# A four-layer graph network on one core: the copy of x in pieces on SyncE, and full-precision window sums in the out stage

### Which function is being tuned?

```python
h = jnp.maximum(_layernorm(x, axis=-1), 0.0)
# layer 0, the edge network: summed by row = src
msg = jnp.concatenate([h[row], h[col], edge_attr], axis=-1)
x = x + segment_sum(relu(msg @ W1 + b1) @ W2 + b2, row)
...   # layer 1: weighted sums; layer 2: normalised sums, 128 -> 512 -> 128
h = jnp.maximum(_layernorm(x, axis=-1), 0.0)
# layer 3, the out stage
x = x + relu(segment_sum(h[src], dst) @ W + b)
```

### What was edited?

The one copy on ScalarE's queue goes. SyncE copies x to x1 in 64 pieces of 1,600 rows (0.8 MB), eight with each of the first eight turns of its loads; at most four are under way. What waited for the copy waits for the pieces. In the out stage rows are no longer split: ScalarE writes them once, in full, and TensorE sums them with `sumsT`, as in stage x2.

```diff
+            def copy_piece(k):
+                if k >= 4:
+                    sp.wait_ge(x1_copied[k % 4], 16 * (k // 4))
+                lo = PIECE * min(k, 62) + (N - 62 * PIECE) // 2 * max(k - 62, 0)
+                hi = lo + (PIECE if k < 62 else (N - 62 * PIECE) // 2)
+                sp.dma_start(x1[lo:hi, :].rearrange("(a r) f -> a (r f)", r=10), x[lo:hi, :].rearrange("(a r) f -> a (r f)", r=10)).then_inc(x1_copied[k % 4], 16)
             def near_loads(at):
+                c = at(0).n if at(0) and at(0).i is None else PIECES
+                pieces = [k for k in range(8 * c, 8 * c + 8) if k < PIECES]
                 if at(0):
                     load_near(at(0))
+                for k in pieces[0:3]:
+                    copy_piece(k)
                 if at(1):
                     load_attributes(at(1))
+                for k in pieces[3:6]:
+                    copy_piece(k)
                 if at(3):
                     load_idx_row(mlp, src_pad, at(3))
+                for k in pieces[6:8]:
+                    copy_piece(k)
...
-            act.dma_start(x1[0:N, :].rearrange("(a r) f -> a (r f)", a=4000), x.rearrange("(a r) f -> a (r f)", a=4000)).then_inc(x1_set, 16)
...
                     one_hot(w_out, two)
-                    dve.wait_ge(gra.xn_ready, two.n + 1)
-                    V.tensor_tensor(low[:, two.slot(), 0:TILES, :].bitcast(F32R), xn2(two)[:, 0:TILES, :],
-                                    high[:, two.slot(), 0:TILES, :], ALU.subtract).then_inc(out_split, 1)
...
-                    for s in range(TILES):
-                        if s == 0:
-                            act.wait_ge(gra.norm_ready, at(1).n + 1)
-                        for to in (high[:, at(1).slot(), s, :].bitcast(F32R), xn2(at(1))[:, s, :]):
-                            ins = S.activation(to, rows4(at(1))[:, s, :], ACT.Relu, bias=nmr[:, at(1).slot(), s:s + 1],
-                                               scale=rstd[:, at(1).slot(), s:s + 1])
-                    ins.then_inc(gra.xn_ready, 1)
+                    normalise(gra, at(1), TILES, ACT.Relu, xn2(at(1)), rows4(at(1)))
...
-                    pe.wait_ge(out_split, t.n + 1)
-                    wait_past(pe, w_out.sums_out, t.n - 1)
-                    for s, part_of in by_reach():
-                        for part in (low, high):
-                            ins = T.matmul(part_of(bank[t.slot()][:, :]), part[:, t.slot(), s, :].bitcast(F32R), part_of(eq[:, t.slot(), s, :]).bitcast(F32R),
-                                           start=(s == 1 and part is low), stop=(s == 2 and part is high))
-                    ins.then_inc(gra.summed, 1)
+                    pe.wait_ge(gra.eq_ready, t.n + 1)
+                    pe.wait_ge(gra.xn_ready, t.n + 1)
+                    sumsT(w_out, t, xn2(t)).then_inc(gra.summed, 1)
```

More of the change, by code:

```diff
@@ L35 @@
 RING = 8
+PIECE = 1600
+PIECES = 64
+assert 0 < N - 62 * PIECE <= 2 * PIECE and (N - 62 * PIECE) % 20 == 0
 ROW_BLOCKS = 4
@@ L318, in build @@
         node_stored = [sem(f"node_stored{u}") for u in range(4)]
+        x1_copied = node_loaded
+        X1_COPIED = 16 * (PIECES // 4)
         class Flow:
@@ L323, in __init__ @@
                 self.loads, self.stores = 16 * loads, 16 * stores
-                self.loads_before = after.loads_before + after.loads * NODE_TURNS // 4 if after else 0
+                self.loads_before = after.loads_before + after.loads * NODE_TURNS // 4 if after else X1_COPIED
                 self.stores_before = after.stores_before + after.stores * NODE_TURNS // 4 if after else 0
@@ L378, in build @@
         split_ready = sem("gcn_rows_split")
-        out_split = sem("out_rows_split")
         own_added = sem("x3_own_rows_added")
@@ L567, in load_near, with near_network @@
                                  x[bass.ds(firsts[s], NEAR), :].rearrange("(p j) f -> p (j f)", j=CHUNKS)).then_inc(near_in[t.slot()], 16)
+            def copy_piece(k):
[4 more added lines that the diff above has]
+                sp.dma_start(x1[lo:hi, :].rearrange("(a r) f -> a (r f)", r=10), x[lo:hi, :].rearrange("(a r) f -> a (r f)", r=10)).then_inc(x1_copied[k % 4], 16)
             def near_loads(at):
+                c = at(0).n if at(0) and at(0).i is None else PIECES
+                pieces = [k for k in range(8 * c, 8 * c + 8) if k < PIECES]
                 if at(0):
                     load_near(at(0))
+                for k in pieces[0:3]:
+                    copy_piece(k)
                 if at(1):
                     load_attributes(at(1))
+                for k in pieces[3:6]:
+                    copy_piece(k)
                 if at(3):
                     load_idx_row(mlp, src_pad, at(3))
+                for k in pieces[6:8]:
+                    copy_piece(k)
+            def near_network():
+                run(sp, Part(EDGE_TURNS, 3, near_loads), oldest=10)
             def mlp_loads(at):
@@ L584, in batched_loads @@
             def batched_loads():
+                for k in range(PIECES):
+                    copy_piece(k)
                 run(sp, Part(EDGE_TURNS - 1, 1, mlp_loads))
@@ L587, in batched_loads @@
                 load_idx_row(mlp, src_pad, Turn(None, EDGE_TURNS - 1))
-            edge_network(sp, lambda: run(sp, Part(EDGE_TURNS, 3, near_loads)), batched_loads)
+            edge_network(sp, near_network, batched_loads)
             def set_targets():
@@ L649, in x1_whole @@
             def x1_whole():
-                sp.wait_ge(x1_set, 112)
+                sp.wait_ge(x1_set, 96)
+                for u in range(4):
+                    sp.wait_ge(x1_copied[u], X1_COPIED)
                 sp.wait_ge(mlp.scattered, 64 * EDGE_TURNS)
@@ L746, in near_step @@
                             if old.first():
-                                gate((x1_set, 112))
+                                gate((x1_set, 96))
+                                for u in range(4):
+                                    gate((x1_copied[u], X1_COPIED))
                         gate((mlp.scattered, 64 * old.n + 32 * b))
@@ L754, in near_step @@
                     gather_window_blocks((new.n - 2) // 3, (new.n - 2) % 3)
-            step, lag = edge_step(mlp, x, 8, mlp.xn_ready, x1, mout, 5, [(x1_set, 112)])
+            step, lag = edge_step(mlp, x, 8, mlp.xn_ready, x1, mout, 5, [(x1_set, 96)] + [(x1_copied[u], X1_COPIED) for u in range(4)])
             edge_network(pool, lambda: run(pool, Part(EDGE_TURNS, RING, near_step), unroll=RING), lambda: run(pool, Part(EDGE_TURNS, lag, step)))
```

### What does the profiler show before the change?

The page is one execution under the profiler, slowest core; times in us unless marked ns, Lnnn a source line. Parts: engine busy times, 40 slices in busy tenths (PEclk is TensorE's granted clock), DMA queues, the critical chain, the costliest instruction groups (busy, mean ns, idle before and its releaser), DMA issues.

```text
span 5869.4 us, 119386 instructions
## 1 busy us (share of the span) xinstructions
PE 4985.1 (85%) x30754; PEld 3923.1 (67%) x30754; DVE 3932.0 (67%) x15299; ACT 2762.6 (47%) x7059; POOL 3390.4 (58%) x3207
## 2 busy tenths in 40 slices
PE   0699999999588888879999999999977777566666
PEld 0467767776467777767777777777777777555555
DVE  1365666556389999985555555555557778788888
ACT  0355555555289999981111111111123333388887
POOL 0677777777555555543333333333257777677776
PEclk9999999999799999999999999999989999899999
DMA  9666666666356666654343433444357777666666
GB/s 324 174 145 141 146 144 143 144 146 144 64 172 193 193 190 193 192 186 123 117 119 116 120 117 118 119 117 120 109 177 247 241 242 249 203 186 188 187 188 177
DMA packets 608213, 970.66 MB, mean 165 GB/s; under 512 B 157339, under 2 KB 260885, under 8 KB 607295
## 3 DMA queue, kind: packets, MB, share of 16 engines
q1 hardware_dynamic: 461156, 711.08, 38.4%
q0 software_dynamic: 145792, 206.63, 17.2%
q10 hardware_dynamic: 1147, 51.78, 2.6%
HBM read 683.58 MB, written 336.72 MB: 174 GB/s over the span
## 4 chain that ended last, share of the span: by engine, by line
PE 54%; DVE 15%; issue 12%; POOL 8%; DMA 6%; SPq 3%; ACT 2%; DVEq 1%; POOLq 0%; ACTq 0%
PE bank L1863 12%; PE bank L1868 12%; POOL rows L772 8%; PE bank_pair L1765 5%; PE bank L1774 3%; PE bank L1772 3%; PE bank_pair L1953 3%; DMA rows<-z,wgidx 3%; PE bank L1803 3%; PE bank L1773 3%; PE bank_pair L1792 3%; SPq L516 2%; DVE nstats L963 2%; DVE nt L1321 2%; DVE stats L963 2%
## 5 line engine op out<-in xcount | busy, mean ns | idle before, releaser
L772 POOL DMA_INDIRECT rows<-x,wgidx x1176 | 1131.1, 962 | 631.5 <-ACT xn L1453 303.0
L772 POOL DMA_INDIRECT rows<-h,wgidx x588 | 555.4, 944 | 1077.8 <-DVE wgidx L1277 916.7
L1561 ACT ACTIVATE nhid<-bank,gb 128x512 f32<-128x512 f32 x392 | 269.4, 687 | 1381.9 <-PE bank L1868 1381.9
L1290 DVE TENSOR_SCALAR eq<-node_no,win_key 128x352 fp32r<-128x352 f32 (+2 forms) x2352 | 757.8, 378 | 22.4 <-PE bank_pair L1934 19.2
L1934 PE MATMUL bank_pair<-rows,eq 128*128 128x128 f32 x4704 | 592.8, 287 | 207.5 <-DMA rows<-z,wgidx 122.5
L772 POOL DMA_INDIRECT rows<-z,wgidx x588 | 609.9, 1037 | 239.2 <-issue 162.4
L1863 PE MATMUL bank<-gw,nhid 128*128 128x128 f32 x6272 | 736.2, 276 | 1.8 <-issue 1.8
L1934 PEld LDWEIGHTS bank_pair<-rows,eq 128*128 128x128 f32 x4704 | 565.8, 200 | 234.6 <-issue 234.3
L1863 PEld LDWEIGHTS bank<-gw,nhid 128*128 128x128 f32 x6272 | 716.0, 192 | 3.4 <-issue 3.4
L1868 PE MATMUL bank<-nT,gw 128*128 128x512 f32 x1568 | 707.1, 594 | 0.0
L741 POOL DMA_INDIRECT rows<-in_x_dram,gidx x392 | 396.7, 1012 | 279.4 <-DVE gidx L1038 160.3
(11 more groups left out here) (205 smaller groups left out, 10704.2 us busy)
## 6 DMA issues: line engine op xcount, KB each, us to landing
na<-x SPq DMA_DIRECT2D x392, 256.0 KB
x<-nt SPq DMA_DIRECT2D x196, 256.0 KB
h<-no SPq DMA_DIRECT2D x196, 256.0 KB
na<-h SPq DMA_DIRECT2D x196, 256.0 KB
nb<-dinv_rows SPq DMA_DIRECT2D x196, 256.0 KB
z<-no SPq DMA_DIRECT2D x196, 256.0 KB
na<-z SPq DMA_DIRECT2D x196, 256.0 KB
nb<-x SPq DMA_DIRECT2D x196, 256.0 KB
```

The source lines that it names most:

```text
L772: pool.indirect_dma_start(rows4(t)[:, s, :], None, of, bass.IndirectOffsetOnAxis(ap=wgidx[:, t.slot(4), s:s + 1], axis=0))\
L1290: ins = V.tensor_scalar(reached(eq[:, t.slot(), s, :], s).bitcast(F32R), reached(node_no[:, :], s), win(win_key, t)[:, s:s + 1], None, ALU ...
L1561: S.activation(nhid[:, c, :], bank[1 + c][:, :], ACT.Relu, bias=gb1[:, c:c + 1]).then_inc(ghid_act, 1)
```

### How fast was the old version?

| | before |
|---|---|
| time, median of three runs | 5872.88 us |
| profiled execution: its time, its span | 5871.11 us, 5869.4 us |
| busy: TensorE, VectorE, GpSimd, ScalarE | 85%, 67%, 58%, 47% |
| queue q10, which holds the copy of x | 51.78 MB, 2.6% of 16 engines' span |
| edge network, first product of a turn (L1765), in the chain | turn 0 at 194.05 us, turn 5 at 253.88, turn 8 at 294.92, then every 13.68 us |
| L1909, full-precision sums of stage x2 (bank<-eq,xw) | 412.1 us for 1,176 records |
| L1895 and L1898, TensorE's other products of the out stage, 5100 to 5700 us | 66.7 and 172.0 us |

### Did it help?

The edit saved 0.63% of the run time.

The kernel with the change took 5817.53 us, the median of 20 runs (5807.19 to 5891.7), against 5876.44 us before (20 runs, 5863.38 to 5880.65). The ratio is 0.9937, with a 95% interval of 0.9908 to 0.9966: faster by some 0.6%. The runs of before lie within 18 us of each other. Those of the change form two groups: 13 lie between 5807.19 and 5820.46 us, and seven between 5876.66 and 5891.7 us, no faster than before. TensorE's mean granted clock doesn't part the groups: 0.971 to 0.974 in the lower, 0.970 to 0.974 in the upper. The profiled execution (5810.26 us, span 5808.5 us) belongs to the lower group.

What follows compares the result with a forecast made beforehand. Transfers were to bind the first eight turns, then TensorE at 13.68 us a turn, and GpSimd's gathers the out stage. The sum was 5873 - 29 (start) - 15 (out stage) = 5829 us, range 5780 to 5872.

Steps and rivals of the forecast that it cites:

- the main mechanism: At the start, constants and first loads no longer wait behind the 51.2 MB copy; first load at about 45 us, before 185.69.
- the start: Setup and first eight turns: turn 8 multiplies at about 266 us, before 294.9; some 29 us gained.
- the out stage: Last stage, 196 turns: GpSimd's gathers fill about 3.9 us a turn; 0.08 us a turn saved, about 15 us.
- the copy as a debt: First eight turns: the copy still needs 160 us of full transfer time, 20 us a turn, making turns about 27 us.
- The estimate for turn 8: Edge turns: turn 8 multiplies at about 45 + 216 + 5 = 266 us, before at 294.9 us.
- The setup: Before the first turn: constants need some 10 us in place of about 155, first node load leaves at about 45 us.
- The turn: Each of the first eight turns: 20 us for copy pieces plus about 7.5 us of own transfers, about 27 us.
- From there TensorE sets 13.68 us a turn as before: Edge turns after turn 8: TensorE keeps 13.68 us a turn, so some 29 us gained of the 140 remain.
- GpSimd's waits for others: Out stage: GpSimd's gathers fill the turn of about 3.9 us; it waits 17.8 of 600 us for others.
- The strongest way to slower: SyncE's queue, pieces and loads in order: turns of 36 us, turn 8 at 338 us, no out-stage gain, 5916 us.

### Why was the prediction right, and where it was not?

The prediction said 5829 us, a range of 5780 to 5872, and faster at 0.74. The median came out at 5817.53 us, ratio 0.9937 (0.9908 to 0.9966). Direction, range and the main mechanism held. That the median lies within 12 us of the forecast is partly luck: the start, forecast at 29 us, gave 49.2, the out stage, forecast at 15, gave 8.7 in the profile, and a third of the runs gained nothing, which it didn't foresee.

**The main cause.** Constants and lists no longer load behind the 51.2 MB copy, and the copy runs beside the first eight edge turns. The load of one bias row took SyncE's queue 0.43 us in place of 24.28, and the first load of a turn left at 30.4 us in place of 185.7. GpSimd's first store onto x1 left at 228.0 us in place of 279.1, and the last at 1552.4 in place of 1601.6: of the 60.9 us between the profiled spans, 49.2 come from there. With the copy in pieces alone, seven of twelve runs took 5807.7 to 5826.0 us against 5868.7 before, the other five 5884.0 to 5892.4; with the out stage changed alone the ratio was 0.9991 (0.9982 to 0.9999).

**Most of the early start is given back.** The prediction took the copy as a debt: its transfer time stays, and the first eight turns become bound by transfers, at 27 us each. Turns 0 to 8 took 24.7 us each (37.9 to 235.5 us, over eight). Copying everything twice moved turn 8 by 153.6 us, the transfer time of 51.2 MB at the rate of that stretch. So 155 us of earlier loads became 51 us of earlier stores: before, the first store came late because GpSimd's gathers began late, at 174.07 us; now GpSimd is ready early and stands 58.0 us until the last piece has landed. The Trainium skill's page "DMA: Bandwidth & Descriptors" says under "Issuing engines are not separate DMA queues" that transfers run on the same 16 DMA engines whichever engine started them. The trace agrees: the 16 engines were full at a share of 0.97 and 319 GB/s in the first 100 us when ScalarE had started the copy, and at 0.98 to 1.01 and 331 to 343 GB/s from 50 to 200 us when SyncE had.

**The estimate for turn 8 was too late by 30 us.** It had 266 us, and the trace 235.5. The setup was over-sized: 45 us to the first load, where it took 30.4. The turn was over-sized by 2.3 us, eight times.

**The step that failed** is "From there TensorE sets 13.68 us a turn as before". TensorE did take 13.68 us a turn from turn 9 on, and its last turn came 56.5 us earlier (first product at 1455.8 us in place of 1512.3). But the edge network ends with GpSimd's last stores, and these came only 49.2 us earlier. GpSimd's chain fills a turn as TensorE's does: from 400 to 1400 us, beside its instructions and some 0.3 us between them, it waited almost only for its own stores to land, 60.5 us in all (55.0 before). It works ahead of TensorE, its gathers 19.2 us before their turn's first product; with the change, where it stood 58.0 us until the last piece had landed, only 12.2. (With the copy in the first six turns that wait was 11.2 us, and the lead 33.1.) These 7.0 us less of lead are what the end lost against TensorE's 56.5. The time from the first store to the last was 1322.5 us before, 1324.4 with the change, and 1333.2 with the copy in the first six turns, where TensorE's turn 8 was 21 us later and the end the same. So over these three the end followed GpSimd's first store to within 11 us, and TensorE's turn 8 only to within 21.

**What the prediction didn't foresee** is that in seven of 20 runs the gain is lost. With the copy in the first eight turns GpSimd's gathers start 12.2 us ahead of their turn's first product, before the change 19.2 us. Taking lead away, by holding the first store until TensorE's first products of turn 8, put all eight runs between 5875.7 and 5904.3 us: the lead was 6.8 us, the stores took 1386.0 us from first to last in place of 1324.4, with GpSimd waiting 111.5 of 1000 us for its stores to land in place of 60.5, and VectorE 251.9 for gathered rows. So a lead that small costs the gain. Giving lead, by copying in the first six turns, put all four runs between 5803.0 and 5810.4 us, with 33.1 us; that agrees, but four runs would miss the slower group by chance about once in six times. That the seven slow runs had lost their lead wasn't seen, and what makes one run of the same program fall into one group and the next into the other stays open.

**The out stage** was sized at 15 us. In the profile it took 751.6 us in place of 760.3, 8.7 us less; alone it brought 4 to 5 us. GpSimd's gathers did set the pace, as the prediction said. But what it expected to save, GpSimd's waits for others, 17.8 us in 600, didn't go: the wait for ScalarE fell from 14.4 to 0.6 us, and one for VectorE's indices grew from 3.4 to 32.9. VectorE, with its subtraction gone, now waits for the gathers, and the gathers for indices that VectorE writes only after it has read the earlier rows. What did shrink is the gathers themselves, from 972 to 957 ns, which is 8.8 us for the stage's 588. In the profiles of all runs the stage took 758.4 to 760.3 us in the three kernels with rounded and full rows and 748.5 to 758.3 us in the five with full rows alone; with the out stage changed alone it was 758.3, with gathers of 973 ns. Why the gathers are shorter in some of these kernels isn't shown.

**The strongest way to slower** named SyncE's queue: pieces and loads in one order, with turns of 36 us. It didn't come: they took 24.7 us. Here the other queue was the worse place: with the copy left whole on ScalarE's queue, and started when the first turn's node rows had landed, four node loads took 92.05 us to issue, turn 8 came at 289.7 us, 5 us earlier than before, and the kernel took 5854.4 us against 5868.7. With pieces under way in SyncE's own queue four such loads took 3.03 us to issue. The Trainium skill's page "DMA: Bandwidth & Descriptors" says under "Queues, rings and completion order" that each DMA engine goes round between the queues a whole packet at a time; with large packets in the other queue, each small one would then wait for one of them. The trace agrees by an estimate: the whole copy ran as 800 packets of 64,000 bytes that took 3.06 us each (median), a node load is 128 packets, eight for each of 16 engines if they are spread evenly, and eight times 3.06 us are 24.5, near the 23 us of a node load and the 24.28 us of a bias row beside the copy. The pieces' packets are not much smaller, 51,200 bytes, so packet size alone doesn't explain the gain; pieces on ScalarE's queue, which would part the cutting from the queue, were not run.

### What carries over to other kernels?

A large copy that only a late consumer needs should not stand between the start and the first loads; here it helped to cut it into pieces and to put these into the queue whose loads had to get through; which of the two mattered wasn't tested. Book its transfer time in full where it lands: a second copy of 51.2 MB cost 153.6 us. When two engines have loops of nearly the same length, ask which one the moved work holds back, and how far ahead it runs afterwards: here the end followed GpSimd's first store more closely than the turns of TensorE, which looked 100% busy. Take several runs of a change before believing its profile: the one profiled here showed a gain of 61 us that a third of the runs didn't have.

### What did the runs show that was not expected?

- GpSimd's lead over TensorE stayed the same, within about 1 us, from about turn 12 to the last turn, and took few values: but for the kernel whose first store was held (6.8 us at turn 40), the seven profiled kernels, before and after among them, had about 12.2, 19.2 or 33.1 us, with steps of 7.0 and 13.9 us, close to half a turn and one turn of 13.68 us. A turn of GpSimd has two like halves of two gathers and two stores. What holds it at those places wasn't tried.
- The cost of a small load beside a large transfer in another queue: 24.28 us against 0.43 us for the same row of constants.
